# Second cross-attention: value matmuls grouped by pairs of key tiles, with a fourth buffer of exponentials

## The diff under test

There are four `p1` buffers instead of three. The value matmuls of an even key tile are no longer issued in its round; those of an even tile and the next odd tile are issued together at the end of the odd tile's round, behind both maxima, the projections and the next scores. In the kernel before they stood between the two maxima of each round. The copy of the finished sum (`keep_pv`) moves on VectorE behind the second maximum of the last tile; one `pick_rows` of the last samples moves behind the value matmuls.

```diff
-        p1 = [sb(f"p1_{s}", [P, 2, 2 * QCOLS], scope=two) for s in range(3)]
+        p1 = [sb(f"p1_{s}", [P, 2, 2 * QCOLS], scope=two) for s in range(4)]
...
             def values1(s, t):
-                p = p1[t % 3][:, :, :].rearrange("p a c -> p (a c)")
+                p = p1[t % 4][:, :, :].rearrange("p a c -> p (a c)")
...
                         for k in range(2):
-                            if k == 1 and t == 0:
-                                pe.wait_ge(v_kept, (b + 1) * KC)
-                                pe.wait_ge(pv_bank_free, b + 1)
-                            if k == 1:
-                                values1(s, t)
                             if t < KT - 4 and not final:
                                 maximum(b + 1, 1 - s, i + s, PAIRS + 2 * t + k)
...
-                        if last and s == 0 and t + 2 == KT:
-                            pe.wait_ge(v_kept, B * KC)
-                            pick_rows(1, 0, PS[0]).then_inc(sums_done, 1)
                         if t + 2 == KT and not final:
 
                             pe.wait_ge(c_loaded[1 - s], 64 * (i + s + 1))
                             pe.wait_ge(qs_done, b + 2)
                             scores1(1 - s, 0)
+                        if t % 2 == 1:
+                            if t == 1:
+                                pe.wait_ge(v_kept, (b + 1) * KC)
+                                pe.wait_ge(pv_bank_free, b + 1)
+                            values1(s, t - 1)
+                            values1(s, t)
+                        if last and s == 0 and t + 1 == KT:
+                            pe.wait_ge(v_kept, B * KC)
+                            pick_rows(1, 0, PS[0]).then_inc(sums_done, 1)
...
-                        nc.scalar.activation(p1[t % 3][:, :, :], wide[t % 2][:, :, 0:2 * QCOLS], ACT.Exp, scale=SCALE1).then_inc(exp1_done, 1)
+                        nc.scalar.activation(p1[t % 4][:, :, :], wide[t % 2][:, :, 0:2 * QCOLS], ACT.Exp, scale=SCALE1).then_inc(exp1_done, 1)
...
-                                if t == KT - 1:
-                                    keep_pv(b)
+                        if t == KT - 1:
+                            keep_pv(b)
```

## The computation

```python
q = query @ Wq + bq
k, v = split(context @ Wkv + bkv)              # per head: 16 columns
scores = einsum('bhid,bhjd->bhij', q, k) * hd ** -0.5
scores = where(mask, -inf, scores)
attn = softmax(scores, axis=-1)
out = einsum('bhij,bhjd->bhid', attn, v)
return out @ Wout + bout
```

## Where the time went without the edit

| | |
|---|---|
| Measured, median of three runs | 925.71 us |
| Profiled execution, span | 928.8 us |
| PE (TensorE matmuls) busy | 862.7 us, 93% |
| PEld (TensorE weight loads) busy | 563.4 us, 61% |
| DVE (VectorE) busy | 561.9 us, 60% |
| ACT (ScalarE) busy | 376.8 us, 41% |
| Maximum reductions (line 1237) | 384 of 687 ns |
| Exponentials (line 977) | 192 of 915 ns |

### One profiled run, no edit

The page is one execution under the profiler, slowest core; times in us unless marked ns, Lnnn a source line. Parts: engine busy times, 40 slices in busy tenths (PEclk is TensorE's granted clock), DMA queues, the critical chain, the costliest instruction groups (busy, mean ns, idle before and its releaser), DMA issues.

```text
span 928.8 us, 16418 instructions
## 1 busy us (share of the span) xinstructions
PE 862.7 (93%) x5665; PEld 563.4 (61%) x5665; DVE 561.9 (60%) x1272; ACT 376.8 (41%) x716; POOL 135.2 (15%) x130
## 2 busy tenths in 40 slices
PE   5899999999999799699999999999999999999696
PEld 5446555555599657436666676666667666756342
DVE  2455666666601255596677777767777777723577
ACT  2343333333300045324454645555455555432153
POOL 3010000000000501022101222221122222000022
PEclk9986999999999789768999999999999999998698
DMA  9402333333400018404567556666665575310000
GB/s 216 152 0 102 134 122 137 125 126 126 138 1 0 1 35 233 109 0 131 136 181 200 162 169 184 187 167 180 182 176 168 169 202 148 92 71 1 1 0 20
DMA packets 39766, 108.79 MB, mean 117 GB/s; under 512 B 6389, under 2 KB 7970, under 8 KB 39482
## 3 DMA queue, kind: packets, MB, share of 16 engines
q1 hardware_dynamic: 32826, 83.26, 32.9%
q0 software_dynamic: 6912, 25.17, 7.2%
HBM read 82.63 MB, written 25.72 MB: 117 GB/s over the span
## 4 chain that ended last, share of the span: by engine, by line
PE 72%; DMA 9%; SPq 8%; DVE 8%; issue 2%; ACT 1%; POOLq 0%; DVEq 0%
PE bank L544 11%; PE bank L724 9%; PE bank L744 9%; DMA kstack<-k_rows 7%; PE wide L737 6%; PE wide L558 6%; PE bank L610 5%; PE bank L655 4%; SPq L357 4%; DVE mx L1237 3%; PE wide L841 2%; PE bank L545 2%; PE bank L533 2%; PE bank L551 2%; PE bank L731 2%
## 5 line engine op out<-in xcount | busy, mean ns | idle before, releaser
L1237 DVE TENSOR_REDUCE mx<-bank 112x1 f32<-112x512 f32 x384 | 257.1, 687 | 111.4 <-PE bank L724 111.3
L977 ACT ACTIVATE p<-wide 128x896 f32<-128x896 f32 x192 | 174.1, 915 | 132.4 <-PE wide L737 132.4
L724 PE MATMUL bank<-kstack,qm 97*112 97x512 f32 x384 | 177.7, 475 | 15.4 <-DMA kstack<-k_rows 13.3
L737 PE MATMUL wide<-qs,kstack 128*128 128x224 f32 x768 | 136.0, 303 | 0.2 <-ACT p L977 0.2
L737 PEld LDWEIGHTS wide<-qs,kstack 128*128 128x128 f32 x768 | 112.2, 195 | 28.9 <-issue 23.8
L744 PE MATMUL bank<-p,V 128*32 128x168 f32 (+1 forms) x2304 | 129.3, 300 | 0.0
L544 PE MATMUL bank<-ctxT,qslot 128*128 128x216 f32 x224 | 112.6, 593 | 1.2 <-ACT qk L896 1.2
L744 PEld LDWEIGHTS bank<-p,V 128*32 128x32 f32 x2304 | 75.5, 109 | 53.0 <-issue 42.9
L724 PEld LDWEIGHTS bank<-kstack,qm 97*112 97x112 f32 x384 | 70.2, 183 | 59.4 <-DVE mx L1237 29.4
L902 ACT ACTIVATE p<-bank,nmax 128x216 f32<-128x216 f32 x112 | 48.5, 436 | 122.0 <-DVE nmax L1103 122.0
L443 POOL DMA_DIRECT2D k_rows<-k x48 | 33.0, 687 | 352.9 <-DVE k L1194 349.9
(11 more groups left out here) (176 smaller groups left out, 947.7 us busy)
## 6 DMA issues: line engine op xcount, KB each, us to landing
kstack<-k_rows SPq DMA_DIRECT2D x144, 256.0 KB
ctxT<-in_ctxT SPq DMA_DIRECT2D x32, 768.0 KB, 6.9
k_rows<-k POOLq DMA_DIRECT2D x48, 512.0 KB, 3.1
ctxn<-in_ctxn SPq DMA_DIRECT2D x16, 756.0 KB
w<-in_w SPq DMA_DIRECT2D x3, 512.0 KB
f<-in_f SPq DMA_DIRECT2D x2, 768.0 KB
kstack<-mask_rows SPq DMA_DIRECT2D x48, 8.0 KB
qs<-negmT SPq DMA_DIRECT2D x48, 1.0 KB
```

The lines of the kernel that those rows point to most:

```text
L724: pe.matmul(psum[0:PQ, :], q, kstack[s][0:MAX_ROW, pair // 2, c * 512:(c + 1) * 512], start=True, stop=True).then_inc(m1_done, 1)
L737: mm = pe.matmul(wide[t % 2][:, g // 2, (g % 2) * QCOLS:(g % 2 + 1) * QCOLS], kstack[s][:, g, t * P:(t + 1) * P], qs[s][:, g, :, :], start ...
L977: nc.scalar.activation(p1[t % 3][:, :, :], wide[t % 2][:, :, 0:2 * QCOLS], ACT.Exp, scale=SCALE1).then_inc(exp1_done, 1)
L1237: nc.vector.tensor_reduce(mx3[:, pair, c:c + 1], psum[0:PQ, :], AX, ALU.max).then_inc(m1_kept, 1)
```

## Timing with the edit

New time over old: 1.045, so slower.

The change makes the kernel 4.5% slower: 965.58 us (median of four runs, 962.59 to 968.8) against 924.21 us for the kernel before (median of four runs: the three of before and one more). The ratio is 1.045, with a 95% interval of 1.0403 to 1.0497. The profiled execution of the changed kernel took 962.59 us and has a span of 960.9 us.

The account below looks back on a forecast made before the run. The prediction took a loop through TensorE and VectorE over two PSUM banks as the bound: 5 x 0.64 + 3 x 0.74 - 0.24 = 5.2 us per sample, about 15 samples, +78 us, less 10 to 20 returned: 989 us, range 955 to 1010.

Parts of the forecast that it names:

- Grouping saves the gaps around the value matmuls: TensorE, second attention: a pair of key tiles has the 0.24 and 0.17 us gaps once, costing 3.14 us, 0.24 less.
- Bunching the maxima costs more than that: Second attention: four maxima on two PSUM banks make a pair of tiles take 4.02 us, 0.64 more than before.
- A key block between two reductions delays the fourth maximum again: VectorE, three of six pairs per sample: keeping a key block between two maxima adds 0.74 us each.
- The pairs with a key block: Three of six pairs per sample: each was to lose 0.64 us by bunching plus 0.74 us for the key block.
- the return: Whole kernel: 10 to 20 us given back by transfers now in time and stalls partly hidden.
- The sum: Second attention: 5 x 0.64 + 3 x 0.74 - 0.24 = 5.2 us per sample, about 15 samples, +78 us.
- Waits for transfers give something back, 10 to 20 us: Whole kernel: transfers that now come in time, and stalls partly hidden, may return 10 to 20 us.
- The way to the other side, 903 us if the reductions kept up: Second attention: reductions keep up, only saved gaps count, 96 x 0.24 = 23 us, kernel 903 us; faster given 0.07.

## Afterwards

### Why the prediction was right, and where its sum was too large

The main cause of the 41.4 us is a loop that the change closes between TensorE and VectorE. The maxima have two PSUM banks, and a maximum matmul waits until VectorE has reduced the one two before it. Before the change the four maxima of two key tiles were spread over the time, with scores or values between any two. After it they stand in two bunches with only the scores between, and then all the values come at once. The third and fourth maximum then wait 0.30 and 0.42 us for reductions, VectorE starves during the values (1.25 us idle in a pair of 3.82 us), and TensorE cannot run ahead. Two things show this. With each reduction cut from 0.69 to 0.23 us (64 of 512 columns), the changed order took 891.9 us and the old one 906.5 us, so the same reordering is 14.6 us faster once VectorE frees the banks sooner. With the grouped value matmuls moved back between the two maxima of the odd tile, everything else of the change kept, the kernel took 932.1 us instead of 965.6 us.

The steps of the prediction, one by one:

- *Grouping saves the gaps around the value matmuls.* Right. In rounds without projections the gaps are 0.24 us before the first load of a group and 0.17 us behind its last, before and after the change; a pair now has them once. (Behind a value projection the gap before the values is 0.12 us, behind a key projection 0.76 us.) Without its two waits the pair of 3.82 us would take 3.82 - 0.30 - 0.42 = 3.10 us, 0.29 us less than the 3.39 us of before; 0.24 us had been predicted. On the gaps the Trainium skill, "TensorEngine Tiling (Array Packing)", section "Tiling Modes", says that changing the tiling mode, and not just the tile, drains TensorE. The trace agrees in the rounds without projections: the 128x32 value loads have idle time at both ends of a group, and those within the group follow at about 0.04 us (24 in 0.91 us). But a change of mode is not the only place of such a gap: in the kernel before, score loads behind a key projection, both of 128x128, show 0.24 us twice (at 617.11 and 617.54 us). How much of the 0.41 us is the mode's was not measured.
- *Bunching the maxima costs more than that.* Right in kind, too large in size: 4.02 us for a pair was predicted and 3.82 us came. The way from the first maximum to the fourth was put at 1.99 us and is 841.12 - 839.24 = 1.88 us. Two reductions on end take 1.29 us, not 2 x 0.68, and a load starts about 0.05 us after the reduction that it waits for, not 0.1. The scores behind the values cost 0.44 us where 0.58 had been taken, the values 1.08 us where 1.03 had been.
- *A key block between two reductions delays the fourth maximum again.* Right, and the larger part of the loss: with the block kept ahead of both reductions, where VectorE idles, the changed kernel took 936.0 us, 29.6 us less. It was put at 0.74 us, its full duration. What it adds is 1.08 - 0.42 = 0.66 us, which is the time from its start to the start of the next reduction (610.97 to 611.63 us): an instruction starts on VectorE before the last has quite ended.
- *The pairs with a key block were the mis-sized term.* 3 x 1.38 = 4.14 us per sample had been predicted for them; 1.07 + 1.08 + 0.78 = 2.93 us were measured. Both parts were too large, 0.43 us in place of 0.64 and 0.66 in place of 0.74, which is 0.9 of the 1.2 us; the rest lies in the pair of tiles 6 and 7 and was not traced further. Over 14 samples these 1.2 us make 17 of the 22 us by which the forecast difference (989 against 925.7 us, 63 us with the return taken off) exceeded the measured one. The sum had counted 15 samples at 5.2 us each, where 14 have projections; that makes up most of the rest.
- *Waits for transfers give something back, 10 to 20 us.* Right in size, though the prediction named no row for it: maximum matmuls waited 13.3 us for transfers before and do not wait for them after. It is not that a slower sample lets the keys arrive in time. With each reduction cut to 64 of 512 columns, the new order took about 25.3 us for a sample, less than the 26.9 us of the kernel before, and no maximum waited for a transfer either; with the grouped values moved back between two maxima such waits were there again (10.0 us). So the place of the values matters to it; how, was not shown.
- *The way to the other side, 903 us if the reductions kept up.* That condition is what the short reductions made: there the new order is 14.6 us faster, 1.6%.

The value matmuls were not made costlier by standing 24 in a row (1.08 us to the next load, against 2 x 0.60 us), and in the trace the fourth buffer and the later copy of the sum show no wait of their own on TensorE. The runs do not separate those two from the grouping; together with it, and with the values between the two maxima of the odd tile, they left the kernel 0.8% slower than before. In that order one maximum of most pairs still waits 0.29 us, and a value projection waits 0.61 us per sample for ScalarE to free its bank. No kernel combined a third bank for the maxima with the new order, so its gain with full reductions stays open.

### What to carry to other kernels

Before work is grouped to save gaps on one engine, count what the groups do to the buffers of another: here TensorE issued four maxima at a time over a ring of two buffers and waited 0.72 us for VectorE at such a bunch, 1.38 us with a key block between, though VectorE was busy for only 58% of the span. Compare the ring's latency (0.54 us from a maximum's load to its reduction, 1.29 us for two reductions) with the work left between the bunches. And where a queue is in order, put side work into the time in which that engine starves, not between two steps of the loop: moving the key block ahead of the reductions was worth 29.6 us here.

### What the runs showed of the hardware

A maximum reduction over 64 columns of PSUM still takes 0.225 us in the median, against about 0.69 us over 512: an eighth of the columns costs a third of the time. If the time grows evenly with the columns, that is 1.04 ns for each (0.69 - 0.225 = 0.465 us for 448 columns), and an estimated 0.16 us of each reduction do not depend on them. Run on end, reductions over 512 columns overlap a little: two take 1.29 us, four 2.56 us.
